# Graph network kernel: the radial matmul of the equivariant part over 128 rows, and its messages finished on GpSimd

### Which function is being tuned?

```python
R = relu(abs_distances[:, None] @ w1 + b1) @ w2 + b2   # per edge: 64 hidden values -> 384 radial weights
Y = spherical_harmonics(rel_vec)                       # per edge: 1 + 3 + 5 values
Fj = features[src]                                     # gathered rows, 8 scalars and 8 vectors
for i, (mo, lo) in enumerate([(8, 0), (8, 1)]):        # kinds of output
    acc = zeros((E, mo, 2 * lo + 1))
    for j, (mi, li) in enumerate([(8, 0), (8, 1)]):    # kinds of input
        ...
        for k, lf in enumerate(range(abs(lo - li), lo + li + 1)):
            acc += NORM[i] * einsum('euv,ef,evi,ofi->euo', Rb[..., k], Yf, Fb, W3J[lo, lf, li])
msg = concatenate(msg_blocks)                          # 32 values per edge
out = zeros((6250, 32)).at[dst].add(msg)               # sum at the destination
x = layernorm(x + out)
```

### What does the change do?

`radial` reads all 128 rows of `hid` and of `w2e` in place of 65; rows 65 to 127 are set to zero once, before the loop. `messages` moves from VectorE to GpSimd: the same two tensor operations and the same semaphores, placed in GpSimd's order behind the gathers of the batch after the next and before the next copy of indices. The first body of GpSimd's loop is written out.

```diff
@@ -258,7 +258,7 @@
         stat = in_l1([4, NB])
         pa = u[:]
         hid = xt
-        w2e = sb("w2e", [65, 384])
+        w2e = sb("w2e", [P, 384])
         pb = xs[:].rearrange("p a b c d -> p (a b c d)")[:, 0:4 * 384].rearrange("p (a e i x) -> p a e i x", a=2, e=2, i=3)
         w2raw = xs[:].rearrange("p a b c d -> p (a b c d)")[0:65, 2048:2048 + 384]
         w1c = sb("w1c", [64, 2])
@@ -570,6 +570,20 @@
                 then()
                 nc.gpsimd.tensor_tensor(gq[:, half, :, :, 8:16], t1, t2, ALU.subtract).then_inc(q_done, 1)
 
+            def messages(k, half, batch):
+
+                pool.wait_ge(pr_done, HELD + k + 3)
+                pool.wait_ge(msg_done, HELD + batch)
+                then()
+                along = rp.rearrange("p n (i u) -> p n i u", u=8)
+                nc.gpsimd.tensor_tensor(along, msg[:, half, :, 32:40].unsqueeze(2).to_broadcast([P, 6, 3, 8]),
+                                 unit[:, bass.ds(k, 3)].rearrange("p s e i -> p (s e) i")[:, :, 0:3].unsqueeze(3).to_broadcast([P, 6, 3, 8]),
+                                 ALU.mult).then_inc(rp_done, 1)
+                pool.wait_ge(rp_done, HELD + batch + 1)
+                pool.wait_ge(vr_done, HELD + k + 3)
+                then()
+                nc.gpsimd.tensor_tensor(msg[:, half, :, 0:24], rp, mv[:, half], ALU.add).then_inc(msg_done, 1)
+
             def gathers1(i, half, batch, before):
 
                 k = i * S6 + 3 * half
@@ -585,13 +599,23 @@
             numbers1(0, 0)
             gathers1(0, 0, 0, None)
             numbers1(3, 1)
-            with pool.Fori(0, NBODIES - 1) as i:
+            gathers1(0, 1, 1, (0, 0, 0))
+            numbers1(S6, 0)
+            gathers1(1, 0, 2, (0, 1, 1))
+            messages(0, 0, 0)
+            numbers1(S6 + 3, 1)
+            with pool.Fori(1, NBODIES - 1) as i:
                 gathers1(i, 1, 2 * i + 1, (i, 0, 2 * i))
+                messages(i * S6 - 3, 1, 2 * i - 1)
                 numbers1(i * S6 + S6, 0)
                 gathers1(i + 1, 0, 2 * i + 2, (i, 1, 2 * i + 1))
+                messages(i * S6, 0, 2 * i)
                 numbers1(i * S6 + S6 + 3, 1)
             gathers1(NBODIES - 1, 1, 2 * NBODIES - 1, (NBODIES - 1, 0, 2 * NBODIES - 2))
+            messages(NS - S6 - 3, 1, 2 * NBODIES - 3)
             cross(NBODIES - 1, 1, 2 * NBODIES - 1)
+            messages(NS - S6, 0, 2 * NBODIES - 2)
+            messages(NS - 3, 1, 2 * NBODIES - 1)
 
         @block.tensor
         def _(pe):
@@ -793,7 +817,7 @@
                 pe.wait_ge(pa_done, HELD + k - 1)
                 pe.wait_ge(pb_done, HELD + k - 1)
                 for e in range(2):
-                    rows = hid[0:65, r, e * P:(e + 1) * P]
+                    rows = hid[:, r, e * P:(e + 1) * P]
                     pe.matmul(z_ps(r, 0, HC)[:, e, :], rows, w2e[:, 0:HC], start=True, stop=True)
                     last = pe.matmul(psum[:, 4 + r, e * P:(e + 1) * P], rows, w2e[:, HC:HC + P], start=True, stop=True)
                 last.then_inc(rr_done, 1)
@@ -1492,8 +1516,9 @@
             third, beta2 = 1.0 / sqrt(3.0), n1 * sqrt(3.0 / (8.0 * pi))
             raw = w2raw.rearrange("q (g u v) -> q g u v", u=8, v=8)
             raw11 = w2raw[:, 192:384].rearrange("q (u v k) -> q u v k", v=8, k=3)
-            wa = w2e[:, 0:256].rearrange("q (u t) -> q u t", t=16)
-            wbd = w2e[:, 256:384].rearrange("q (u t) -> q u t", t=16)
+            seq(op.memset(w2e[64:128, :], 0.0))
+            wa = w2e[0:65, 0:256].rearrange("q (u t) -> q u t", t=16)
+            wbd = w2e[0:65, 256:384].rearrange("q (u t) -> q u t", t=16)
             op.tensor_scalar(wa[:, 0:8, 8:16], raw[:, 0], n0 * y0, None, ALU.mult)
             op.tensor_scalar(wa[:, 0:8, 0:8], raw[:, 1], n0 * c1 * third, None, ALU.mult)
             op.tensor_scalar(wa[:, 8:16, 8:16], raw[:, 2], n1 * c1 * third, None, ALU.mult)
@@ -1502,6 +1527,7 @@
             seq(op.tensor_scalar(wbd[:, :, 0:8], raw11[:, :, :, 0], n1 * y0 * third, None, ALU.mult))
             op.scalar_tensor_tensor(wbd[:, :, 0:8], raw11[:, :, :, 2], -beta2 / 3.0, wbd[:, :, 0:8], ALU.mult, ALU.add)
             op.memset(acc1, 0.0)
+            seq(op.memset(hid[64:128, :, :], 0.0))
             op.memset(hid[64:65, :, :], 1.0)
             v.wait_ge(ln_sqrt, 2)
             seq(op.reciprocal(norm[:, 1], norm[:, 0]))
@@ -1559,18 +1585,6 @@
                 if adds is not None:
                     add_messages(adds, (s + 3) % S6, b)
 
-            def messages(k, half, batch):
-
-                v.wait_ge(pr_done, HELD + k + 3)
-                v.wait_ge(msg_done, HELD + batch)
-                along = rp.rearrange("p n (i u) -> p n i u", u=8)
-                op.tensor_tensor(along, msg[:, half, :, 32:40].unsqueeze(2).to_broadcast([P, 6, 3, 8]),
-                                 unit[:, bass.ds(k, 3)].rearrange("p s e i -> p (s e) i")[:, :, 0:3].unsqueeze(3).to_broadcast([P, 6, 3, 8]),
-                                 ALU.mult).then_inc(rp_done, 1)
-                v.wait_ge(rp_done, HELD + batch + 1)
-                v.wait_ge(vr_done, HELD + k + 3)
-                op.tensor_tensor(msg[:, half, :, 0:24], rp, mv[:, half], ALU.add).then_inc(msg_done, 1)
-
             def add_messages(k, s, b):
 
                 v.wait_ge(ag1_done, AHEAD + k + 1)
@@ -1581,21 +1595,17 @@
             prepare(0, 0, 0)
             for s in range(3):
                 products(s, s, 0)
-            messages(0, 0, 0)
             with v.Fori(0, NS // S6 - 1) as i:
                 k = i * S6
                 prepare(i, 1, 2 * i + 1)
                 for s in range(3):
                     products(k + 3 + s, 3 + s, 2 * i + 1, k + s)
-                messages(k + 3, 1, 2 * i + 1)
                 prepare(i + 1, 0, 2 * i + 2)
                 for s in range(3):
                     products(k + 6 + s, s, 2 * i + 2, k + 3 + s)
-                messages(k + 6, 0, 2 * i + 2)
             prepare(NS // S6 - 1, 1, NS // 3 - 1)
             for s in range(3):
                 products(NS - 3 + s, 3 + s, NS // 3 - 1, NS - S6 + s)
-            messages(NS - 3, 1, NS // 3 - 1)
             for s in range(3):
                 add_messages(NS - 3 + s, 3 + s, block_of(NS - 3 + s))
             v.wait_ge(ad_done, HELD + NS)
```

### What does the profiler show before the change?

One profiled execution on the slowest core, in us unless ns is written; L12 is line 12 of the kernel. 1 busy time (PEld: TensorE's weight loads), 2 busy tenths in 40 slices (PEclk: granted clock), 3 DMA queues, 4 the chain that ended last, 5 costly groups with the idle time before them and its releaser, 6 DMA issues. The chain is left out here.

```text
span 7991.3 us, 175409 instructions
## 1 busy us (share of the span) xinstructions
PE 6314.3 (79%) x26512; PEld 4766.8 (60%) x26513; DVE 6291.5 (79%) x12426; ACT 3335.6 (42%) x11055; POOL 5097.1 (64%) x8694
## 2 busy tenths in 40 slices
PE   0588888887757887888775788887877699999998
PEld 0355555555635555555563555555556588888887
DVE  7577777777657777787765787777776899999999
ACT  0144444445214444444521444444453344444444
POOL 1777777774177777777417777777741466666665
PEclk8688999989678999898866899999987555555555
DMA  2111111111011111111101111111110111111111
GB/s 89 42 31 31 31 30 31 33 28 18 0 34 30 30 31 30 31 33 30 18 0 34 30 30 31 30 31 33 30 18 0 42 31 31 32 31 31 32 31 29
DMA packets 214500, 237.82 MB, mean 30 GB/s; under 512 B 72973, under 2 KB 195854, under 8 KB 213902
## 3 DMA queue, kind: packets, MB, share of 16 engines
q1 hardware_dynamic: 93582, 163.43, 6.7%
q0 software_dynamic: 120704, 72.40, 6.0%
HBM read 222.34 MB, written 13.20 MB: 29 GB/s over the span
## 5 line engine op out<-in xcount | busy, mean ns | idle before, releaser
L502 POOL DMA_INDIRECT xg<-table,idx x2808 | 2843.5, 1013 | 1228.4 <-PE psum L639 505.5
L648 PE MATMUL psum<-wz,xt 128*128 x5928 | 1965.5, 426 | 371.6 <-ACT lin L863 173.3
L663 PE MATMUL psum<-px,oh 128*128 128x272 f32 x5616 | 1686.9, 425 | 171.0 <-DVE acc L1222 105.5
L648 PEld LDWEIGHTS psum<-wz,xt 128*128 128x128 f32 x5928 | 1057.5, 208 | 831.4 <-issue 433.0
L845 ACT ACTIVATE dist<-iota_f,ndloc 128x128 f32<-128x128 f32 x2808 | 974.3, 394 | 1240.3 <-PE psum L663 668.4
L663 PEld LDWEIGHTS psum<-px,oh 128*128 128x128 f32 x5616 | 1010.9, 200 | 506.0 <-DVE acc L1222 206.7
L548 POOL DMA_INDIRECT xg<-table,idx x936 | 913.3, 976 | 504.4 <-issue 306.2
L1189 DVE TENSOR_REDUCE lr<-u 128x16 f32<-128x512 f32 x1482 | 1012.8, 686 | 219.7 <-issue 100.4
L1208 DVE TENSOR_TENSOR px<-xs,pg 128x528 f32 (+1 forms) x1404 | 993.1, 707 | 238.0 <-issue 141.4
L797 PE MATMUL psum<-w2e,xt 65*128 65x256 f32 x1872 | 1056.5, 668 | 137.6 <-DVE xs L1546 71.1
L1181 DVE SCALAR_TENSOR_TENSOR u<-psum,atts 128x512 f32<-128x512 f32 x1482 | 1017.4, 686 | 96.1 <-PE psum L650 72.8
(11 more groups left out here) (270 smaller groups left out, 7827.9 us busy)
## 6 DMA issues: line engine op xcount, KB each, us to landing
dr<-dlocs SPq DMA_DIRECT2D x468, 192.0 KB
xg<-table,idx POOLq DMA_INDIRECT x3744
at<-w_rows SPq DMA_DIRECT2D x156, 192.0 KB
fl<-flags SPq DMA_DIRECT2D x30, 576.2 KB
flags<-fl SPq DMA_DIRECT2D x10, 576.2 KB, 3.1
table<-xn SPq DMA_DIRECT2D x3, 784.0 KB, 3.9
xp<-keys SPq DMA_DIRECT2D x5, 385.0 KB, 4.4
u<-keys SPq DMA_DIRECT2D x5, 385.0 KB, 4.4
```

The source lines that it names most:

```text
L502: nc.gpsimd.indirect_dma_start(out=xg[:, s % S6, t, 96:128], out_offset=None, in_=table, in_offset=bass.IndirectOffsetOnAxis(ap=idx[:, s, ...
L648: pe.matmul(out_z, xt[:, r, e * P:(e + 1) * P], wz[:, bass.ds(l, 1), :].rearrange("p o z -> p (o z)"), start=True, stop=False)
L663: last = pe.matmul(agg_ps(r), oh[:, r, e, :], px[:, r, e, :], start=(e == 0), stop=(e == 1))
```

### What were the times without the change?

| | |
|---|---|
| measured | 7986.18 us (7977.65 to 7995.8) |
| profiled execution | 7993.47 us, span 7991.3 us |
| TensorE busy | 6314.3 us (79%) |
| VectorE busy | 6291.5 us (79%) |
| ScalarE busy | 3335.6 us (42%) |
| GpSimd busy | 5097.1 us (64%) |

### Faster or slower?

New time over old: 1.0078, so slower.

The kernel with the change takes 8049.64 us (8 runs, 8044.02 to 8063.42) against 7989.6 us before in 8 runs: the ratio is 1.0078, with a 95% interval of 1.0067 to 1.0089. It is 60 us slower. The profiled execution spans 8061.2 us.

The account below looks back on a forecast made before the run. GpSimd was to become the bound in the equivariant part, giving back most of VectorE's 96 us: (10.87 - 10.72) x 156 batches = about 23 us saved, so 7962 us, range 7885 to 8018.

Parts of the forecast that it names:

- GpSimd's slack: Equivariant part: GpSimd waits for VectorE 1.26 us per batch, so its own work with issue takes about 9.61 us.
- The shading: GpSimd's new batch time, up to 10.78 us, taken as likely 10.7 because part of the issue time may be hidden waiting.
- The cost of the two operations on GpSimd: Message operations moved to GpSimd: about 0.45 and 0.49 us with a 0.23 us wait between, 1.17 us per batch.
- TensorE's clock: Equivariant part: 65 rows seemed to hold it at 0.50; expected to rise clearly, with TensorE leaving the bound.
- the attention layers: Evidence for the clock's rise: matmuls filling 128 rows there show 0.8 to 0.9 at no higher busy share.
- The time taken off VectorE: Two operations leave each equivariant batch, 0.305 + 0.309 us; all on VectorE's path, 96 us over 156 batches.
- The way to a slower kernel that was named: Clock stays 0.50, TensorE stands still some 0.7 us per batch behind GpSimd: 11.1 us, kernel about 8020 us; slower 0.20.

### Why was the prediction wrong?

The prediction was 7962 us, 0.3% faster, with 7885 to 8018 us as its range and a chance of 0.20 for slower; measured were 8049.64 us.

**The main cause of the loss: GpSimd had less room than the moved work needs.** A batch is three steps with six gathers, and there are 156. The kernel before took 10.87 us per batch. GpSimd's own row of work and gaps that it always has was 10.09 us of that, and only 0.78 us was waiting. The two operations of the messages add about 1.1 us there (0.45 + 0.49 us busy, 0.21 us between them, less a small overlap), so its row became 11.19 us with 0.09 us of waiting, and the batch takes 11.28 us. 156 batches at 0.41 us more are 64 us, and 60 us were measured. Moving the messages alone, at 65 rows, made the kernel 0.92% slower; the 128 rows alone left it at 1.0001. Three unrelated operations on GpSimd, with the messages on VectorE, made it 1.15% slower, so GpSimd's load is enough by itself to make the loss. With the messages on GpSimd but two of its other products left out, the loss was gone (0.22% faster than before). One operation more on top of the change, for which nothing waits, cost 0.8% further.

**The step that failed: GpSimd's slack.** The prediction took the 115.5 us that the profile put down to VectorE, 1.26 us per batch, as room, set GpSimd's own cycle at 9.61 us and the new one at up to 10.78 us, and then shaded it down to about 10.7 because some of the issue time might be hidden waiting. The wait that is put down to the last releaser held fixed parts. Behind its copy of indices GpSimd stands 0.92 us ahead of the next gather in any case, and as long as VectorE came later still, VectorE was named for the whole, 2.07 us in every other batch. Some 26 of the 115.5 us were not even that, but the ordinary gap of 0.30 us ahead of a batch's fourth gather. The shading had a true core: the 1.25 us behind the copy in the batches between were called issue, and 0.33 us of them were waiting. Taken together, true waiting was 0.78 us and not 1.26, and the correction went the wrong way. The gap showed under its own name just once in 1000 us, with 0.9 us, and that one wait was its price; after the change it showed at 81.6 us. With it the same sum gives 10.09 + 1.1 = 11.2 us, slower than before. Putting the copy of indices ahead of the messages left a gap of 0.44 or 0.80 us in its place and won back about half of the loss (ratio 1.004).

**The cost of the two operations on GpSimd was right:** 1.17 us were forecast, about 1.1 us were measured. By the Trainium skill, "GPSIMD Engine Reference", section 4.1, operations with two inputs are about twice as slow there as on VectorE; the traces show 0.45 and 0.49 us for the two that took 0.305 and 0.309 us on VectorE, 1.5 to 1.6 times.

**TensorE's clock rose as forecast, and that was worth nothing here.** The clock was expected to rise once the matmuls fill 128 rows. It went from 0.50 to between 0.81 and 0.84 in the equivariant part, and with the rows alone to 0.85, while TensorE's busy time per 500 us fell from 478 to 336 us and the total stayed where it was. So TensorE, at 96% busy, had not been the bound. VectorE, 95% busy with either number of rows, is what is left, as GpSimd waited 0.78 us per batch. (The forecast rested on the attention layers, taken as filling 128 rows; one line of matmuls there has 96 rows, 64.8 us of work between 1000 and 1400 us.) The Trainium skill, "TensorE: Matmul & The Clock Gate", Part 1, ties the clock to how busy the engine has been. Here TensorE kept the low level, 1.2 GHz, at 94 to 96% busy with 65 rows, and was mostly at the high level, 2.4 GHz, at 65 to 68% busy with 128 rows; as far as busy time goes the measurement differs from the page, and it decides.

**The time taken off VectorE did not come back as time saved, even with room on GpSimd.** 0.61 us per batch left VectorE, 96 us in all. With GpSimd relieved by about 1.2 us per batch (two products of another part left out) the kernel with the change was 0.22% faster than the one before, not 1%. In that kernel GpSimd finishes the messages late, TensorE's sum begins 2.6 us late for want of them, and VectorE stands 0.52 us of each 10.79 us batch ahead of its addition of that sum, where it stood 0.0 us with the messages on VectorE. That the late sum is what it waits for follows from the code, but the profile names it for 11.7 of 48.6 us only, so this part is argued and not shown. The prediction did not count this wait.

**The way to a slower kernel that was named** had the clock staying at 0.50 and TensorE standing still behind each batch. TensorE did stand still (308.9 us in 1000), but at a high clock and because GpSimd was behind; with 65 rows, where the clock stayed at 0.50, the loss was the same within the intervals (0.92% against 0.78%). The path to slower was the one that the prediction used for its own sum, with a slack mis-sized by 0.5 us.

### What carries over to other kernels?

An engine's room is its cycle less its busy time less every gap that it cannot avoid. A wait names only the last releaser, so subtract the fixed latency under it (here 0.92 us between an index copy and the gather that reads it) before calling it slack. The smallest gap seen at the same place in the loop gives that latency, even if it occurs only once. Work moved to an engine that works through its own long row in order can be paid for twice: in that engine's cycle, which was shown here, and in how late its result comes for those who wait, which was not.

### What did the runs show of the hardware that was not expected?

- Where a gather follows GpSimd's own copy of indices directly, it never started sooner than 0.91 us after the copy, in any kernel here, and in the kernel with the change it took 0.91 to 0.93 us every time, against 0.30 or 0.31 us after another gather. With the two message operations between copy and gather, the gather still started 0.44 us behind them in one half of the loop's body and about 0.80 us behind them in the other.
- TensorE's granted clock followed the rows in use and not its busy time: 0.50 at 94 to 96% busy with 65 rows, 0.80 to 0.85 at 65 to 69% busy with 128 rows of which 63 hold zeros.
- VectorE's product of two operands in SBUF, 128 by 144, took 0.308 us on average with the rows alone and 0.486 us (0.307 to 0.627) with three more operations on GpSimd. There it took 0.61 or 0.62 us in every other batch, where it ran beside GpSimd's own two products of operands in SBUF, and mostly 0.36 to 0.38 us in the batches between, where it ran beside a gather. The Trainium skill, "SBUF — State Buffer", section "Who interferes with whom", says that a VectorE instruction with two SBUF inputs contends with a GpSimd instruction that reads SBUF; the trace agrees, with the 0.62 us. It played no part in the kernel with the change, where that product took 0.303 us.
